# ScalarE applies the first and second layers' norms from scale and shift columns

**Trace summary.** The page is one execution under the profiler, slowest core; times in us unless marked ns, Lnnn a source line. Parts: engine busy times, 40 slices in busy tenths (PEclk is TensorE's granted clock), DMA queues, the critical chain, the costliest instruction groups (busy, mean ns, idle before and its releaser), DMA issues. The chain is left out here.

```text
span 7254.7 us, 97157 instructions
## 1 busy us (share of the span) xinstructions
PE 4647.9 (64%) x17764; PEld 3428.7 (47%) x17765; DVE 4357.8 (60%) x10677; ACT 2519.5 (35%) x7211; POOL 4201.7 (58%) x3750
## 2 busy tenths in 40 slices
PE   6366666641544444665555555648578888888799
PEld 4243334320332333454444444435466666666688
DVE  3366666676555555784444444445488888888554
ACT  0133333242333333222222222212265666566443
POOL 1566666623666666238888888851466666666210
PEclk8667676665677777897777777779788888888899
DMA  5344444424555555117777777765455666666110
GB/s 185 107 106 107 107 107 110 105 84 138 178 169 177 171 171 175 59 58 104 104 104 104 104 104 104 104 129 174 140 169 166 173 174 175 171 172 175 52 31 29
DMA packets 645960, 920.27 MB, mean 127 GB/s; under 512 B 93664, under 2 KB 502624, under 8 KB 645793
## 3 DMA queue, kind: packets, MB, share of 16 engines
q0 software_dynamic: 277536, 586.87, 36.2%
q1 hardware_dynamic: 348818, 311.90, 15.1%
q10 hardware_dynamic: 19440, 19.79, 0.8%
HBM read 742.43 MB, written 175.77 MB: 127 GB/s over the span
## 5 line engine op out<-in xcount | busy, mean ns | idle before, releaser
L1665 POOL DMA_INDIRECT gcn<-c_update,c_target x832 | 1320.4, 1587 | 276.3 <-issue 223.2
L1301 PE MATMUL psum<-g_rows,g_onehot 128*128 x1664 | 601.9, 510 | 809.3 <-DVE acc L1268 264.5
L2027 POOL DMA_INDIRECT s_rows<-kv,s_idx x832 | 810.9, 975 | 519.3 <-PE psum L2128 251.0
L674 POOL DMA_INDIRECT e_rows<-hrow,e_idx x832 | 817.6, 983 | 487.3 <-issue 238.2
L1187 POOL DMA_INDIRECT g_rows<-x,g_idx x784 | 768.0, 980 | 425.9 <-issue 225.1
L737 PE MATMUL psum<-e_rows,e_onehot 128*128 128x265 f32 x1664 | 672.5, 559 | 306.9 <-DVE acc L831 142.0
L1301 PEld LDWEIGHTS psum<-g_rows,g_onehot 128*128 128x128 f32 x1664 | 379.8, 248 | 1031.4 <-issue 979.4
L1613 PE MATMUL psum<-c_same,c_onehot 128*128 128x128 f32 x1664 | 358.7, 383 | 648.4 <-DVEq L1591 648.2
L1613 PEld LDWEIGHTS psum<-c_same,c_onehot 128*128 128x128 f32 x1664 | 305.0, 274 | 753.0 <-DVEq L1591 432.9
L737 PEld LDWEIGHTS psum<-e_rows,e_onehot 128*128 128x128 f32 x1664 | 397.4, 264 | 519.5 <-DVE acc L831 233.9
L2114 PE MATMUL psum<-queries_sums,s_spread 128*128 x1664 | 551.4, 489 | 96.6 <-issue 73.1
(11 more groups left out here) (354 smaller groups left out, 8857.7 us busy)
## 6 DMA issues: line engine op xcount, KB each, us to landing
g_attr<-in_edge_attr SPq DMA_DIRECT2D x196, 512.0 KB
c_srow<-rows_src SPq DMA_DIRECT2D x208, 256.0 KB
e_drow<-rows_dloc SPq DMA_DIRECT2D x208, 128.0 KB
s_drow<-rows_dloc SPq DMA_DIRECT2D x208, 128.0 KB
s_feat<-in_edge_feat SPq DMA_DIRECT2D x832, 32.0 KB
n_sums<-gcn SPq DMA_DIRECT2D x100, 256.0 KB
e_rows<-hrow,e_idx POOLq DMA_INDIRECT x832
gcn<-c_update,c_target POOLq DMA_INDIRECT x832
```

Of the source, the lines that this page charges most:

```text
L674: pool.indirect_dma_start(rows[u][:, s, 0:D + H], None, k.hrow, bass.IndirectOffsetOnAxis(ap=idx[u][:, s:s + 1], axis=0)).then_inc(gathere ...
L1301: pe.matmul(k.psum[:, s, 0:D], onehot[q % 2][:, s, :], rows[:, bass.ds(m[q % 2 * GROUP + s], 1), :].rearrange("p o d -> p (o d)"), start=T ...
L1665: pool.indirect_dma_start(k.gcn[a], bass.IndirectOffsetOnAxis(ap=target[q][:, a:a + 1], axis=0), update[q][:, a, :], None, compute_op=ALU. ...
L2027: pool.indirect_dma_start(rows[at.u][:, st, 0:2 * D], None, k.kv, bass.IndirectOffsetOnAxis(ap=idx[at.u][:, st:st + 1], axis=0)).then_inc( ...
```

**Timings so far.**

| what | value |
|---|---|
| time, median of 3 runs | 7,251.59 us |
| profiled execution, its own time | 7,256.34 us |
| its span | 7,254.7 us |
| TensorE busy | 4,647.9 us (64%) |
| VectorE busy | 4,357.8 us (60%) |
| ScalarE busy | 2,519.5 us (35%) |
| GpSimd busy | 4,201.7 us (58%) |
| mean granted TensorE clock | 0.768 of full |

**Computes.**

```python
def _layernorm(x, axis=-1, eps=1e-05):
    m = jnp.mean(x, axis=axis, keepdims=True)
    v = jnp.var(x, axis=axis, keepdims=True)
    return (x - m) / jnp.sqrt(v + eps)

# layer 0: attention over edges, then
x = _layernorm(x + _L0_gnn_ref(x, edge_index, ...), axis=-1)
# layer 1: z = x + segment_sum(relu(x[src] + edge_attr), dst)
#          h = relu(z @ W1 + b1) @ W2 + b2
#          its own norm, with gain:  (h' - mu) * rsqrt(var + eps) * gamma + beta,  h' = x + relu(h)
x = _layernorm(x + _L1_gnn_ref(x, edge_index, ...), axis=-1)
# layer 2 starts with support = x @ W
```

**Change tried.**

`norm_apply` (VectorE: reciprocal, then subtract and multiply on 256 columns for each of two tiles) is replaced in both stages by `norm_scale` on VectorE, which makes two columns, and `norm_rows` on ScalarE, which applies them. The single step `norm` or `inner_norm` becomes two or three, and the orders of steps on VectorE and ScalarE are new.

```diff
+def norm_scale(dve, ch, mean_var, std, shift):
+    ch.then(dve.reciprocal(std[:], std[:]))
+    ch.then(dve.scalar_tensor_tensor(out=shift[:], in0=mean_var[:, :, 0], scalar=-1.0, in1=std[:],
+                                     op0=ALU.mult, op1=ALU.mult))
+
+def norm_rows(act, out, value, std, shift):
+    for t in range(2):
+        ins = act.activation(out[:, t, :], value[:, t, :], ACT.Identity, bias=shift[:, t:t + 1], scale=std[:, t:t + 1])
+    return ins
...
 def gat_finish
...
+            def norm(it, b):
+                act.wait_ge(scale_ready, it * PAIRS + b + 1)
+                wait_if_any(act, stored[b], it * 16)
+                norm_rows(act, out[b], y[b], std[b], shift[b]).then_inc(out_ready, 1)
...
-            staged([(0, weigh_own), (2, root)])(act)
+            staged([(2, norm), (0, weigh_own), (1, root)])(act)
...
             def combine(it, b):
...
+                dve.wait_ge(out_ready, m + 1)
...
-            def norm(it, b):
+            def scale(it, b):
...
                 dve.wait_ge(std_ready, m + 1)
-                wait_if_any(dve, stored[b], it * 16)
-                norm_apply(dve, ch, out[b], y[b], mean_var[b], std[b])
-                dve.sem_inc(out_ready, 1)
+                norm_scale(dve, ch, mean_var[b], std[b], shift[b])
+                dve.sem_inc(scale_ready, 1)
...
-            staged([(1, combine), (2, norm)])(dve)
+            staged([(2, scale), (1, combine)])(dve)
...
 def gin_nodes
...
-            staged([(5, keep_support), (0, copy_z), (1, hide), (4, copy_out), (3, root), (2, root_inner)])(act)
+            def norm_inner(it, b):
+                act.wait_ge(inner_scaled, it * PAIRS + b + 1)
+                norm_rows(act, y[b], y[b], std[b], shift[b]).then_inc(inner_normed, 1)
+
+            def norm_out(it, b):
+                act.wait_ge(out_scaled, it * PAIRS + b + 1)
+                wait_if_any(act, stored[b], it * 16)
+                norm_rows(act, out[b], y[b], std[b], shift[b]).then_inc(out_ready, 1)
+
+            staged([(2, root_inner), (3, root), (2, norm_inner), (3, norm_out), (4, copy_out), (5, keep_support),
+                    (0, copy_z), (1, hide)])(act)
...
             def residual(it, b):
...
+                dve.wait_ge(out_ready, m + 1)
                 dve.wait_ge(h_done, m + 1)
...
-            def inner_norm(it, b):
+            def inner_scale(it, b):
...
                 dve.wait_ge(inner_std, m + 1)
-                norm_apply(dve, ch, y[b], y[b], mean_var[b], std[b])
+                norm_scale(dve, ch, mean_var[b], std[b], shift[b])
+                dve.sem_inc(inner_scaled, 1)
+
+            def inner_finish(it, b):
...
+                dve.wait_ge(inner_normed, m + 1)
                 ch.then(dve.tensor_tensor(y[b][:], y[b][:], over_tiles(rows3[:, 1, :]), ALU.mult))
...
-            def outer_norm(it, b):
+            def outer_scale(it, b):
...
                 dve.wait_ge(std_ready, m + 1)
-                wait_if_any(dve, stored[b], it * 16)
-                norm_apply(dve, ch, out[b], y[b], mean_var[b], std[b])
-                dve.sem_inc(out_ready, 1)
+                norm_scale(dve, ch, mean_var[b], std[b], shift[b])
+                dve.sem_inc(out_scaled, 1)
...
-            staged([(4, outer_norm), (3, inner_norm), (2, residual)])(dve)
+            staged([(2, residual), (3, inner_finish), (2, inner_scale), (3, outer_scale)])(dve)
```

More of the change, by code:

```diff
@@ L991, in gat_finish @@
         std = [sb(f"n1_std{b}", [P, 2]) for b in B]
+        shift = [sb(f"n1_shift{b}", [P, 2]) for b in B]
         consts, diff_ready, exps_ready, coef_ready, chain = (
@@ L994, in gat_finish @@
         loads = [sem(f"n1_loads{b}") for b in B]
-        own_ready, var_ready, std_ready, out_ready = (
-            sem(f"n1_{n}") for n in ("own_ready", "var_ready", "std_ready", "out_ready"))
+        own_ready, var_ready, std_ready, scale_ready, out_ready = (
+            sem(f"n1_{n}") for n in ("own_ready", "var_ready", "std_ready", "scale_ready", "out_ready"))
         stored = [sem(f"n1_stored{b}") for b in B]
@@ L1095, in combine @@
                 assert ch.n == 9
-            def norm(it, b):
+            def scale(it, b):
                 m = it * PAIRS + b
-                ch = Chain(dve, norm_chain, m * 3)
+                ch = Chain(dve, norm_chain, m * 2)
                 dve.wait_ge(std_ready, m + 1)
-                wait_if_any(dve, stored[b], it * 16)
-                norm_apply(dve, ch, out[b], y[b], mean_var[b], std[b])
-                dve.sem_inc(out_ready, 1)
-                assert ch.n == 3
-            staged([(1, combine), (2, norm)])(dve)
+                norm_scale(dve, ch, mean_var[b], std[b], shift[b])
+                dve.sem_inc(scale_ready, 1)
+                assert ch.n == 2
+            staged([(2, scale), (1, combine)])(dve)
 def gin_edges(nc, k, src_cols, edge_attr):
@@ L1336, in gin_nodes @@
         std = [sb(f"n2_std{b}", [P, 2]) for b in B]
+        shift = [sb(f"n2_shift{b}", [P, 2]) for b in B]
         consts = sem("n2_consts")
@@ L1344, in gin_nodes @@
              "support_ready"))
-        beta_added = sem("n2_beta_added")
-        setup, outer_chain, inner_chain, norm_chain = (
-            sem(f"n2_{n}") for n in ("setup", "outer_chain", "inner_chain", "norm_chain"))
+        beta_added, inner_scaled, inner_normed, out_scaled = (
+            sem(f"n2_{n}") for n in ("beta_added", "inner_scaled", "inner_normed", "out_scaled"))
+        setup, outer_chain, inner_chain, norm_chain, scale_chain = (
+            sem(f"n2_{n}") for n in ("setup", "outer_chain", "inner_chain", "norm_chain", "scale_chain"))
         block = ctx.enter_context(nc.Block())
@@ L1498, in residual @@
                 assert ch.n == 5
-            def inner_norm(it, b):
+            def inner_scale(it, b):
                 m = it * PAIRS + b
-                ch = Chain(dve, norm_chain, m * 8)
+                ch = Chain(dve, scale_chain, m * 2)
                 dve.wait_ge(inner_std, m + 1)
-                norm_apply(dve, ch, y[b], y[b], mean_var[b], std[b])
+                norm_scale(dve, ch, mean_var[b], std[b], shift[b])
+                dve.sem_inc(inner_scaled, 1)
+                assert ch.n == 2
+            def inner_finish(it, b):
+                m = it * PAIRS + b
+                ch = Chain(dve, norm_chain, m * 5)
+                dve.wait_ge(inner_normed, m + 1)
                 ch.then(dve.tensor_tensor(y[b][:], y[b][:], over_tiles(rows3[:, 1, :]), ALU.mult))
@@ L1508, in inner_norm @@
                 norm_stats(dve, ch, y[b], stats[b], mean_var[b], var_ready)
-                assert ch.n == 8
-            def outer_norm(it, b):
+                assert ch.n == 5
+            def outer_scale(it, b):
                 m = it * PAIRS + b
-                ch = Chain(dve, outer_chain, m * 3)
+                ch = Chain(dve, outer_chain, m * 2)
                 dve.wait_ge(std_ready, m + 1)
-                wait_if_any(dve, stored[b], it * 16)
-                norm_apply(dve, ch, out[b], y[b], mean_var[b], std[b])
-                dve.sem_inc(out_ready, 1)
-                assert ch.n == 3
-            staged([(4, outer_norm), (3, inner_norm), (2, residual)])(dve)
+                norm_scale(dve, ch, mean_var[b], std[b], shift[b])
+                dve.sem_inc(out_scaled, 1)
+                assert ch.n == 2
+            staged([(2, residual), (3, inner_finish), (2, inner_scale), (3, outer_scale)])(dve)
 def gcn_edges(nc, k):
```

**Forecast.** The prediction took a ring of waits through VectorE, ScalarE and TensorE to bound the second layer's slots: 7,252 + 63 (ring) + 40 (clock) - 1 (first layer), about 7,350 us, range 7,302 to 7,420.

**After the run.** Slower: a run takes 2.1% more time than it did.

| what | before | after |
|---|---|---|
| time, median of 8 runs each | 7,248.07 us | 7,403.36 us |
| ratio, 95% interval | | 1.0211, 1.0194 to 1.0228 |
| profiled execution, its own time | 7,256.34 us | 7,426.95 us |
| its span | 7,254.7 us | 7,425.3 us |
| mean granted TensorE clock | 0.768 | 0.758 |

The changed kernel is 2.1% slower, about 155 us; 7,350 us was predicted, with a range of 7,302 to 7,420. The two profiled executions lie 170.6 us apart. Edge stages whose code is the same in both hold some of that: the first residual addition of the first layer's stage comes 9.8 us later already. So the stages are compared by their own length here.

A forecast was written before the change was run, and what follows sets the result against it.

The forecast's parts named there:

- norm_out: Second layer's stage: ScalarE runs it before copy_out, which support waits for, closing the ring; 0.84 us of the slot.
- The ring at the full clock: Second layer's stage: waits through VectorE, ScalarE and TensorE make a slot 12.1 us against 9.1, +63 us.
- VectorE's part: Second layer's ring: 6.0 us a slot, 5.2 from gamma multiply to last aggregate plus an estimated 0.8 for four small operations.
- The clock: Second layer's stage: TensorE idles almost 5 us a slot; a lower clock adds 80 us at most, half taken, +40.
- some 21 full slots: Second layer's stage: slots charged 3.0 us each for the ring, as the first few lack part of it; +63 us.
- The first layer: First layer's stage: VectorE's saved applications and the square root's exposed trip to ScalarE nearly cancel, 0 to -3 us over 25 pairs.
- The other side: Second layer's stage: project done when residual is reached, TensorE's 6.6 us a pair holds; 7,190 us; faster given 0.05.

**Why the prediction was right, and which sizes were off.**

**The main cause.** The change made the kernel 2.1% slower (7,403 against 7,248 us) because the new order of steps in the second layer's node stage closes a ring of waits that lets no slot overlap the next: VectorE's residual waits for TensorE's project, project stands behind support in TensorE's order, support waits for copy_out, ScalarE's copy of the turned rows out of PSUM, and that copy stands in ScalarE's order behind the norms, which wait for the end of VectorE's previous slot. A slot grew from 9.07 to 15.10 us, 24 times, 145 of the 155 us. With nothing altered in the changed kernel but ScalarE's order (the four PSUM copies and activations first, roots and norms last) a slot took 7.23 us and the kernel came to 0.9926 of the time before. The work that moved was not the loss.

**What closes the ring.** The prediction named one step, norm_out, which ScalarE runs ahead of copy_out. That was too narrow. With norm_out moved to the end of ScalarE's slot the ring stayed closed, at 13.60 us a slot and 1.0141 of the time before: norm_inner, still ahead of the copies, waits for the end of VectorE's slot as well.

**The ring at the full clock.** The prediction added up the ring as 12.1 us a slot against 9.1 and took 63 us; its terms sum to 12.0. The path was right; its length at the full clock is 12.9 us, as the slots showed in which 12 extra matmuls kept TensorE busy during its idle stretch. Two terms were too small. VectorE's part was put at 6.0 us and took 6.88: the addition of x and beta behind the gamma multiply, 0.69 us in the kernel before, took 1.63 us. Before and after, in all 25 pairs:

```profile
L1507 DVE TENSOR_TENSOR n_y<-n_y,n_x x25: 691/692/693, 3013.7 to 3231.5; 128x512 f32<-128x512 f32 x25
```

```profile
L1547 DVE TENSOR_TENSOR n_y<-n_y,n_x x25: 692/1633/1634, 3035.4 to 3392.5; 128x512 f32<-128x512 f32 x25
```

In one slot it started at 3,156.50 us, 0.52 us into a GpSimd addition that ran until 3,157.58 us, and ended 0.55 us after it. The Trainium skill, "SBUF — State Buffer", section "Who interferes with whom", says that a VectorE instruction with two SBUF inputs contends with a GpSimd instruction that reads SBUF, over a port pair that is an exclusive lock. The trace agrees: the part left after GpSimd's end, 0.55 us, is most of the 0.69 that the addition takes alone. The other term is norm_out: the prediction read 0.84 us from two activations with a bias column and no scale column, and two with both took 1.07 here. They also differ in what they read, PSUM in the first case and SBUF in the second, and no run separates the two.
**The clock.** The prediction saw that TensorE would idle for about 5 us in each slot, bounded the cost of the lower clock level at 80 us and took half, 40 us. The half was a guess, and that it came near is luck. The granted clock of the stage fell from 0.98 to 0.73, TensorE's idle stretch, read in one slot, was 6.6 us, and the cost about 52 us. Filling that stretch in four slots of five with matmuls whose results are thrown away brought the clock to 0.92 and the ratio from 1.0211 to 1.0150. The Trainium skill, "TensorE: Matmul & The Clock Gate", section "HAM oscillation — how this bites in real kernels", tells of the same pattern with waits for DMA: the array falls to half rate in each wait and starts the next burst slow. The trace agrees: support and project, which follow the idle stretch, ran slow (3.78 and 3.09 us, against 1.89 each) and the work behind them at full speed (the mix at 1.89 us in the same slot), so the lower level fell on the very steps that the ring holds.

**How many slots.** The prediction counted some 21 full slots. The first two after the start took 10.3 and 13.8 us, and all others 14.7 to 16.2, so 22 is what the trace shows. Ring and clock together were put at 103 us and measured 145: these sizes are 42 of the 53 us between 7,350 and 7,403. The stage's end after the last residual, longer by 4.9 us, was not in the sum; the few us left lie within the interval.

**The first layer.** The prediction said that the exposed trip of the root to ScalarE and the saved applications nearly cancel, 0 to -3 us. The stage's slots gained 2.0 us, and with this stage alone changed the kernel took 0.9987 of the time before (0.9976 to 0.9999). VectorE idles 0.36 us a slot for the root, as foreseen.

**The other side.** The prediction named the opposite case, in which TensorE's project is done when VectorE reaches its residual and TensorE's own work of 6.6 us a pair holds the stage, with 7,190 us. It was not this kernel. Reordering ScalarE came close to it: 7.23 us a slot and 0.9926 of the time before, which on the 7,252 us of the prediction is 7,198 us.

**What to carry to other kernels.**

Before work is moved between engines that run fixed orders of steps, write for each engine which step of which slot waits for which, and follow the waits around: a cycle that returns to its start one slot later sets the period to its full length, whatever the engines' busy shares are; in the stage that lost here no engine was busy for more than 56% of the time. The steps that feed the next engine belong ahead of those that wait for the end of another engine's slot; here that order alone was worth 2.8% (ratio 1.0211 against 0.9926). Here the ring cost twice, some 93 us by its length and 52 by the clock, as the matmuls on the ring are those that run just after TensorE's idle stretch.

**What the runs showed of the hardware.**

- More work made the kernel faster. Twelve matmuls, 5.34 us in TensorE's idle stretch of each of four slots in five, brought those slots to 12.9 us, where the slots of the kernel without such matmuls took 14.7 to 16.2 us.
- VectorE and GpSimd stretched each other: VectorE's 512-column addition of two SBUF tiles took 1,633 ns in place of 692, and GpSimd's addition of beta, which ran at the same time, 1,604 ns in place of 1,258. In the kernel before the price lay on the outer norm, 1,329 ns against 410 for the same instruction in the inner norm, where GpSimd was idle; taking the norm away from VectorE moved the collision to another instruction and did not end it.
- An activation of 256 columns with scale and bias columns takes 585 ns; one from PSUM with a bias column alone takes 471.
